# A five-layer graph network on one core: first layer summed per basis, last norm's squares on ScalarE

## The chip, the cores and the metric

One core of a Trainium2 chip runs the whole kernel in one launch. The metric is device time in microseconds; each kernel's runs are given as a median with the lowest and the highest. In the profile PE is TensorE's matmul (PEld its weight loads), DVE is VectorE, ACT is ScalarE, POOL is GpSimd, SP is SyncE.

## The reference

3125 nodes with 128 features, 100000 edges sorted by destination. Four blocks of the form x = x + layer(relu(layernorm(x))) run one after the other; the third holds two layers, so there are five. The first and the last matter here:

```python
def _L0_gnn_ref(x, edge_norm, bases, w_comp, edge_src, edge_dst, edge_type):
    W = jnp.einsum('rb,bio->rio', w_comp, bases)          # 8 relations, 4 bases
    msg = x[edge_src] * edge_norm[:, None]
    seg = edge_type * N + edge_dst
    agg = jax.ops.segment_sum(msg, seg, num_segments=R * N)
    out = jnp.einsum('rni,rio->no', agg.reshape(R, N, -1), W)
...
    out = mean @ W_rel.T + b_rel + x[:res_size] @ W_root.T    # the last layer
    norm = jnp.linalg.norm(out, axis=-1, keepdims=True)
    return out / jnp.maximum(norm, 1e-12)
```

The second layer is a weighted neighbour mean with one matrix, the third and fourth are means per relation with ten relations, which come from an argmax over edge features.

## The kernel before, in words

Nodes lie in 25 blocks of 128 (`NB`; the last has 53). Edges lie in 784 tiles of 128 (`NT`), two tiles to a group (`GT`), 392 groups (`NG`). The layers are passes k = 0 to 4. Passes 0, 2 and 3 gather rows: GpSimd runs one indirect DMA a tile (L538, `gather`) into a ring of eight groups (`RING`), with indices that ScalarE stages for it (L690); passes 1 and 4 multiply by an adjacency matrix or use sums that pass 3 has made.

A group of pass 0 on TensorE (`pe_group`) is: for each tile the 128 x 128 messages as weights against a one-hot of 112 columns (L946), which is 8 relations x a window of 14 destination nodes (`WIN`), each hit scaled by the edge's weight; for each tile a count per edge type of ten (L953); for each tile 350 columns of adjacency, kept for pass 1 (L970); and 25 columns that carry adjacency sums over (L975). Two PSUM banks alternate (`BANKS`).

VectorE makes the one-hots three groups ahead (`LAG`, `dve_build`). For every tile: the key one-hot of 112 (L1327, equal and multiply in one operation; `key` is type x 14 + place in the window), and the adjacency one-hot of 350 (L1345). Every four groups (`HALF`), for eight tiles at once: `n_oh` (place, L1315) and `t_oh` (type of ten, L1318). `dve_add` adds a finished bank into a ring of window sums (L1361: 8 + 1 slices of 14).

The work of pass 0 is written out as 24 groups (`HEAD`) and then a loop of 23 turns, one for a block of nodes, each with 16 groups (`BODY`), on VectorE (L1551), TensorE (L1053) and ScalarE (L785). A block is finished inside the loop: in turn 1 VectorE copies its nine sums of 128 out of the ring and clears them (`take`, L614 and L617), folds in turn 3 (L1385, L1388), and normalizes in later turns; in turn 5 TensorE multiplies the eight relation sums by eight weights `wts` (`pe_products`, L1007) and transposes the counts (L1008). Two blocks are left over for the end of the pass. `dve_mix` makes the eight weights from four bases and the coefficients `comp`, in 32 operations behind the first eight groups.

Counted in the built program, VectorE's loops have 283 instructions in pass 0, 295 in pass 2 and 251 in pass 3.

Two waits set the order in a turn of pass 0: VectorE's add of group g waits for TensorE's group g, and TensorE's group g + 2 waits for that add:

```python
            pe.wait_ge(oh_ready, g + (gi * (NG + LAG) + 1))
            pe.wait_ge(acc_done, g + (gi * NG + 1))
...
            dve.wait_ge(seg_done, g + (gi * NG + RING + 1))

            dve.wait_ge(acc_done, g + (gi * NG + BANKS))
```

At the tail (`dve_last`, `pe_last`) 25 blocks of the last layer come in sets of four (`SLOTS`): TensorE multiplies (L1123, and L1074 for adjacency chunks), VectorE adds a block's product (L1489) and makes its square sum (L1491), ScalarE takes the square roots of a set (L838), VectorE inverts and scales into x (L1497, L1498, L1501), SyncE stores.

## Time and profile before

| | us |
|---|---|
| median of 3 runs | 3404.73 |
| lowest, highest | 3398.09, 3411.97 |
| the profiled execution | 3414.79 |
| its span, first to last instruction | 3413.0 |
| TensorE, VectorE, ScalarE, GpSimd busy | 2457.0, 2094.2, 1557.6, 2298.0 |
| mean granted clock of TensorE | 0.817 |

By stage: loads and sorting to about 84 us; pass 0 to 1151; its end and pass 1 to 1320; pass 2 to 2330; pass 3 to 3361; the tail to 3413. TensorE's share of the span, 72%, is a mean over stages that differ: it is nearly always busy in pass 0 and two thirds busy in passes 2 and 3.

How to read it: "idle before" an operation names what ended the idle time. "issue" there means that nothing the profile shows released the engine. A row with x4 or x16 joins operations of one kind that follow each other; its time is from the first one's start to the last one's end.

### The profile page before, as it was taken

Reading aid. Unit: us, or ns where it says so; the run is one execution under the profiler, and the core shown is the slowest. Engines: PE = TensorE matmul, PEld = TensorE weight load, DVE = VectorE, ACT = ScalarE, POOL = GpSimd, SP = SyncE. Lnnn points to the kernel's source line nnn. Section 1 sums busy time; section 2 is a strip of 40 time slices with the busy share of each in tenths; the row PEclk is TensorE's granted clock in tenths of the full one; section 3 lists DMA queues with packets and bytes.
Section 4 is the critical chain, followed back from the end, with each engine's and each line's share of the span. In section 5 each row is a group of like instructions: output and inputs, shape, how many; then the busy total and the mean of one; then the engine's idle time right before and its main releaser. Section 6 shows DMA issues by size and latency. Waiting matters only on the chain.

```text
span 3413.0 us, 70217 instructions
## 1 busy us (share of the span) xinstructions
PE 2457.0 (72%) x11640; PEld 1743.4 (51%) x11641; DVE 2094.2 (61%) x7308; ACT 1557.6 (46%) x4317; POOL 2298.0 (67%) x2379
## 2 busy tenths in 40 slices
PE   0888888898998997666666666665656666666565
PEld 0666666666666544444444444543444444444443
DVE  7766676767767524566666666664355555555556
ACT  1655655656655314666666666661122222222222
POOL 4677777777777203777777777774777777777770
PEclk9999999999999996677777777775576777777776
DMA  3455555555566782222222222221212122112111
GB/s 122 88 108 107 105 106 105 104 105 106 108 133 134 175 286 63 53 54 54 54 54 54 54 54 53 54 54 47 53 53 53 52 52 53 52 52 52 53 52 25
DMA packets 279216, 272.90 MB, mean 80 GB/s; under 512 B 203798, under 2 KB 220704, under 8 KB 278816
## 3 DMA queue, kind: packets, MB, share of 16 engines
q0 software_dynamic: 75264, 154.29, 20.8%
q1 hardware_dynamic: 203680, 116.24, 13.3%
q14 instruction: 256, 2.10, 0.2%
q8 instruction: 16, 0.26, 0.0%
HBM read 203.75 MB, written 66.61 MB: 79 GB/s over the span
## 4 chain that ended last, share of the span: by engine, by line
PE 35%; POOL 25%; issue 21%; DMA 8%; DVE 6%; ACT 2%; DVEq 1%; ACTq 1%; POOLq 0%; SPq 0%; PEldq 0%
POOL work L538 25%; PE bank L970 15%; PE bank L946 9%; DMA work<-node_table,stage 8%; PE bank L1147 4%; PE bank L1011 2%; PE bank L975 2%; PE bank L1007 1%; PE bank L953 1%; DVE agg L614 1%; PE bank L1074 1%; DVE agg L1414 1%; ACT stage L690 1%; DVE work L1327 0%; DVEq L654 0%
## 5 line engine op out<-in xcount | busy, mean ns | idle before, releaser
L538 POOL DMA_INDIRECT work<-node_table,stage x2352 | 2287.1, 972 | 1035.0 <-issue 835.5
L946 PE MATMUL bank<-work 128*128 128x140 f32 (+1 forms) x4704 | 1154.7, 365 | 754.7 <-DMA work<-node_table,stage 328.1
L946 PEld LDWEIGHTS bank<-work 128*128 128x128 f32 x4704 | 840.0, 236 | 1020.7 <-issue 462.9
L970 PE MATMUL bank<-agg 128*128 128x350 f32 (+1 forms) x2352 | 826.0, 464 | 0.0
L1329 DVE TENSOR_SCALAR work<-iota,key 128x140 f32<-128x140 f32 x1580 | 409.4, 300 | 351.2 <-issue 276.3
L665 ACT ACTIVATE agg<-iota,agg 128x128 f32<-128x128 f32 x1580 | 540.2, 390 | 170.0 <-issue 129.7
L683 ACT ACTIVATE agg<-bank 128x350 f32 x784 | 372.2, 475 | 523.1 <-PE bank L975 290.3
L1361 DVE TENSOR_TENSOR agg<-agg,bank 128x140 f32 (+1 forms) x1176 | 335.7, 285 | 401.0 <-PE bank L946 379.3
L970 PEld LDWEIGHTS bank<-agg 128*128 128x128 f32 (+1 forms) x2352 | 370.2, 171 | 118.9 <-issue 6.6
L675 ACT ACTIVATE agg<-agg,cols 128x256 f32<-128x256 f32 (+1 forms) x790 | 401.6, 508 | 29.5
L690 ACT ACTIVATE stage<-src 128x4 int32 (+1 forms) x588 | 115.4, 196 | 649.1 <-PE bank L946 647.6
L1345 DVE TENSOR_SCALAR agg<-iota,agg,weight 128x350 f32<-128x350 f32 x790 | 344.5, 478 | 75.8 <-PE bank L975 59.2
L1327 DVE TENSOR_SCALAR work<-iota,key,weight 128x112 f32<-128x112 f32 x790 | 240.9, 358 | 206.6 <-issue 121.4
L1348 DVE TENSOR_SCALAR agg<-iota_h,agg 128x350 bf16<-128x350 f16 x790 | 236.3, 341 | 0.0
L1414 DVE SCALAR_TENSOR_TENSOR agg<-bank,inv,agg 128x128 f32<-128x128 f32 (+1 forms) x500 | 175.3, 351 | 75.2 <-DVE agg L1414 11.6
L975 PEld LDWEIGHTS bank<-agg,ident 128*128 128x128 f32 x782 | 148.9, 195 | 101.7 <-issue 32.9
L1074 PE MATMUL bank<-agg 128*128 128x512 bf16 (+1 forms) x504 | 160.6, 440 | 10.6 <-DVE hb L1459 10.6
L1011 PE MATMUL bank<-wts,agg 128*128 128x128 f32 (+1 forms) x1000 | 157.3, 327 | 4.9 <-DVE agg L1385 4.9
L1011 PEld LDWEIGHTS bank<-wts,agg 128*128 128x128 f32 (+1 forms) x1000 | 150.3, 235 | 7.2 <-issue 5.9
L1147 PE MATMUL bank<-agg,hb 128*128 128x512 f32 (+3 forms) x350 | 144.8, 564 | 6.2 <-ACT agg L846 6.2
L711 ACT ACTIVATE cols<-f_mv,cols 128x1 f32<-128x1 f32 (+1 forms) x75 | 22.0, 293 | 228.8 <-DVE f_mv L1428 177.4
L975 PE MATMUL bank<-agg,ident 128*128 x782 | 124.6, 247 | 0.8
(167 smaller groups left out, 1500.5 us busy)
## 6 DMA issues: line engine op xcount, KB each, us to landing
adjacency_weights<-agg SPq DMA_DIRECT2D x245, 240.0 KB
agg<-adjacency_weights SPq DMA_DIRECT2D x30, 1280.0 KB, 5.9
work<-node_table,stage POOLq DMA_INDIRECT x2352
agg<-in_logits SPq DMA_DIRECT2D x1, 3920.0 KB, 15.3
node_table<-work SPq DMA_DIRECT2D x48, 64.0 KB
out<-x SPq DMA_DIRECT2D x6, 256.0 KB
node_table<-hb SPq DMA_DIRECT2D x4, 320.0 KB
agg<-adjacency_weights SPq DMA_DIRECT2D x5, 132.5 KB, 2.5
```

What stands on the lines that cost most here:

```text
L538: return pool.indirect_dma_start(dst, None, table, bass.IndirectOffsetOnAxis(ap=index, axis=0))
L665: act.activation(dist[:, j, :], iota[:, 0:P], ACT.Abs, bias=neglo[:, bass.ds(GT * g + j, 1)]).then_inc(dist_ready, 1)
L675: act.activation(lo, dist[:, :, :], ACT.Relu, bias=ones, scale=-1.0).then_inc(lo_ready, 1)
L683: act.activation(to, bank[2 + u % BANKS][:, 0:NB * WIN].rearrange("p (b n) -> p b n", n=WIN), ACT.Copy).then_inc(placed, 1)
L946: last = pe.matmul(ps[:, 0:n], msg[:, s, :], oh[:, s % (OHRING * GT), 0:n], start=(j == 0), stop=(j == GT - 1))
L970: last = pe.matmul(pa, lo, a, start=(j == 0), stop=(j == GT - 1 and carry is None))
L975: last = pe.matmul(first, ident[:, :], abuf[:, :, before, bass.ds(carry, 1)], start=False, stop=True)
L1011: last = pe.matmul(bank[5 + r // 4][0:m, (r % 4) * F:(r % 4 + 1) * F], S[:, r, 0:m], wts[:, r, :], start=True, stop=True)
L1147: last = pe.matmul(bank[0][:, 0:w], hb[0:m, a, :], pieces[0:m, p, i, 0:w], start=(a == 0), stop=(a == NB - 1))
L1329: last = dve.tensor_scalar(o, iota[:, 0:n], key[:, c], None, ALU.is_equal)
L1345: last = dve.tensor_scalar(a_oh_w[:, s, :], iota[:, 0:NB * WIN], akey[:, c], weight[:, c], ALU.is_equal, ALU.mult)
L1361: dve.tensor_tensor(win, win, ps[:, 0:slices * WIN].rearrange("p (r n) -> p r n", n=WIN), ALU.add).then_inc(acc_done, 1)
```

## The change

The sums of pass 0 are kept per basis instead of per relation, since the layer's output is the sum over bases of (sum over edges of weight x comp[type, basis] x row) times that basis. So the one-hot of a tile has 4 x 14 = 56 columns, not 112, and holds weight x comp instead of weight. VectorE makes it for eight tiles at a time, every four groups: a one-hot of the type (`t8_oh`, 64), times `comp` (`picked`, 256), summed over the types (`coef`, 32), times the weight (32), and spread over `n_oh` (`oh_b`, 448). The steps wait for each other on a semaphore of VectorE's own (`coef_step`). The eight key one-hots of these four groups go, as do the weights' mix from the fast path and four of the eight products of a block, which now use `basis`. The ring's slices fall from nine to five, so a take copies 640 elements instead of 1152 and an add 70 instead of 126. `key` holds the type alone.

At the tail VectorE only adds (L1529 of the changed kernel), and ScalarE makes each block's square sum with an activation that accumulates (L854), then the square roots as before.

VectorE's loop in pass 0 has 252 instructions, in pass 2 295 and in pass 3 251 as before. GpSimd's and SyncE's instructions stand as they stood.

```diff
@@ pe_group
-            gi, n = GATHER[k], RELS[k] * WIN
+            gi, n = GATHER[k], SUMS[k] * WIN
...
-                last = pe.matmul(ps[:, 0:n], msg[:, s, :], oh[:, s % (OHRING * GT), 0:n],
-                                 start=(j == 0), stop=(j == GT - 1))
+                hot = (oh_b[:, u // HALF, s % (HALF * GT), :] if k == 0 else
+                       oh[:, s % (OHRING * GT), 0:n])
+                last = pe.matmul(ps[:, 0:n], msg[:, s, :], hot, start=(j == 0), stop=(j == GT - 1))
@@ pe_products
-                for r in range(R0):
-                    pe.matmul(bank[5][0:m, 0:F], S[:, r, 0:m], wts[:, r, :], start=(r == 0), stop=(r == R0 - 1))
+                for r in range(NBASES):
+                    pe.matmul(bank[5][0:m, 0:F], S[:, r, 0:m], basis[:, r, :], start=(r == 0),
+                              stop=(r == NBASES - 1))
@@ dve_build
+                dve.tensor_tensor(t8_oh[:, :, :], iota[:, 0:R0].unsqueeze(1).broadcast_to([P, tiles, R0]),
+                                  key[:, bass.ds(GT * g, tiles)].unsqueeze(2).broadcast_to([P, tiles, R0]),
+                                  ALU.is_equal).then_inc(coef_step, 1)
...
+                dve.wait_ge(coef_step, g + 1)
+                coef_on(dve.tensor_tensor(picked[:, :, :, :],
...
+                                              [P, tiles, NBASES, R0]), ALU.mult), 2)
+                coef_on(dve.tensor_reduce(coef[:, :, :], picked[:, :, :, :], X, ALU.add), 3)
+                coef_on(dve.tensor_tensor(coef[:, :, :], coef[:, :, :],
...
+                                              [P, tiles, NBASES]), ALU.mult), 4)
+                dve.tensor_tensor(oh_b[:, h, :, :].rearrange("p s (c n) -> p s c n", n=WIN),
+                                  n_oh[:, h, :, :].unsqueeze(2).broadcast_to([P, tiles, NBASES, WIN]),
+                                  coef[:, :, :].unsqueeze(3).broadcast_to([P, tiles, NBASES, WIN]),
+                                  ALU.mult).then_inc(oh_ready, HALF)
...
-                if WEIGHTED[k]:
-                    last = dve.tensor_scalar(o, iota[:, 0:n], key[:, c], weight[:, c], ALU.is_equal, ALU.mult)
@@ dve_last
-                        link(dve.scalar_tensor_tensor(y, bank[Y_BANKS[b % len(Y_BANKS)]][0:m, 0:F],
-                                                      invdeg[0:m, b:b + 1], y, ALU.mult, ALU.add))
-                        dve.tensor_tensor_reduce(out=dist[0:m, 0, :], in0=y, in1=y, scale=1.0, scalar=0.0,
-                                                 op0=ALU.mult, op1=ALU.add,
-                                                 accum_out=rstd[0:m, b:b + 1]).then_inc(y_ready, 1)
+                        dve.scalar_tensor_tensor(y, bank[Y_BANKS[b % len(Y_BANKS)]][0:m, 0:F],
+                                                 invdeg[0:m, b:b + 1], y, ALU.mult, ALU.add).then_inc(y_ready, 1)
@@ ScalarE's tail
-                act.wait_ge(y_ready, b1)
+                for b in range(b0, b1):
+                    m = rows(b)
+                    act.wait_ge(y_ready, b + 1)
+                    act.activation(ring_w[0:m, b * F:(b + 1) * F], h2[0:m, b, :], ACT.Square,
+                                   accum_out=rstd[0:m, b:b + 1]).then_inc(squared, 1)
+                act.wait_ge(squared, b1)
                 act.activation(rstd[:, b0:b1], rstd[:, b0:b1], ACT.Sqrt).then_inc(norm_ready, 1)
@@ pass 0's start
-                if k == 0 and r == 0:
-                    dve_mix(dve)
```

VectorE in turn 1 of pass 0's loop, before: the take (COPY), the one-hots for four groups and the first key one-hots, the adjacency one-hots, the add. `agg`, `work` and `cols` are pools of memory that hold the sums, the one-hots and a column of zeros.

```order
L614 COPY agg<-agg 128x1152
L617 COPY agg<-cols 128x9x128
...
L1315 TENSOR_TENSOR n_oh<-iota,local 128x112
...
L1318 TENSOR_TENSOR t_oh<-iota,type 128x80
...
L1327 TENSOR_SCALAR work<-iota,key,weight 128x112
...
L1345 TENSOR_SCALAR agg<-iota,agg,weight 128x350
...
L1361 TENSOR_TENSOR agg<-agg,bank 128x9x14
```

The same turn of the changed kernel:

```order
L627 COPY agg<-agg 128x640
L630 COPY agg<-cols 128x5x128
...
L1339 TENSOR_TENSOR t_oh<-iota,key 128x64
...
L1343 TENSOR_TENSOR n_oh<-iota,local 128x112
...
L1346 TENSOR_TENSOR t_oh<-iota,type 128x80
...
L1352 TENSOR_TENSOR agg<-t_oh,comp 128x256
...
L1356 TENSOR_REDUCE coef<-agg 128x32
...
L1357 TENSOR_TENSOR coef<-coef,weight 128x32
L1360 TENSOR_TENSOR work<-n_oh,coef 128x448
...
L1385 TENSOR_SCALAR agg<-iota,agg,weight 128x350
...
L1401 TENSOR_TENSOR agg<-agg,bank 128x5x14
```

The chain for all eight tiles now stands between the take and the add of turn 1 (and in every fourth turn after it), where the key one-hots of one group stood; the turns between have only adjacency one-hots and the add.

ScalarE at the tail of the changed kernel, whose place held only the square roots (L838) before:

```order
L854 ACTIVATE agg,rstd<-work 128x128 x4
L857 ACTIVATE rstd<-rstd 128x4
```

Each set of four blocks now has four activations of 128 x 128 ahead of its square root, seven sets in all with the last one's single block.

## Rows read from the trace of the kernel before

**Rows 1.** One stretch: busy us (instructions) by engine, clock, DMA.

```profile
170.00:1290.00 1120.00, 1010.88 (x5041) 703.46 (x5042) 726.56 (x2377) 605.00 (x1712) 702.38 (x712) 0.97 0.61 130
```

**Rows 2.** POOL's groups, 200-1100, 2400-3300: busy us, mean ns, idle.

```profile
L538 POOL DMA_INDIRECT work<-node_table,stage x661 | 652.8, 988 | 249.0 <-issue 188.8 <-ACT stage L690 60.2
...
L538 POOL DMA_INDIRECT work<-node_table,stage x721 | 681.4, 945 | 219.7 <-issue 196.0 <-ACT stage L690 23.8
```

**Rows 3.** POOL's waits, 200-1100, 1360-2300: total us, times, longest.

```profile
POOL work L538 <- ACT stage L690: 60.2, 51, 2.8
...
POOL work L538 <- ACT stage L690: 20.4, 67, 0.3
```

**Rows 4.** Waits 200-1100, then DVE's 1400-2300, 2400-3300.

```profile
DVE work L1327 <- issue: 102.4, 58, 4.8
PE bank L946 <- issue: 90.8, 98, 1.7
...
DVE work L1329 <- issue: 167.6, 66, 5.5
...
DVE work L1329 <- issue: 91.3, 57, 2.0
```

**Rows 5.** Timeline 583-596: start us, us, operation, [idle before].

```profile
588.53 0.62 DVE L1327 TENSOR_SCALAR work<-iota,key,weight 128x112 f32<-128x112 f32 x2 [4.82 <-issue]
...
590.93 0.27 DVE L1361 TENSOR_TENSOR agg<-agg,bank 128x126 f32 x1
...
591.30 0.67 PE L946 MATMUL bank<-work 128*128 128x112 f32 x4 [1.03 <-issue]
...
592.61 0.82 DVE L617 COPY agg<-cols 128x1152 f32 x1 [0.15 <-DVE agg L614]
...
594.92 0.28 DVE L1361 TENSOR_TENSOR agg<-agg,bank 128x126 f32 x1
...
595.31 0.67 PE L946 MATMUL bank<-work 128*128 128x112 f32 x4 [1.70 <-issue]
```

**Rows 6.** Timeline of PE just behind it.

```profile
597.83 1.18 PE L946 MATMUL bank<-work 128*128 128x112 f32 x4
...
601.17 2.03 PE L1007 MATMUL bank<-wts,agg 128*128 128x128 f32 x16
```

**Rows 7.** DVE's groups, 200-1100, then 0-84.

```profile
L1327 DVE TENSOR_SCALAR work<-iota,key,weight 128x112 f32<-128x112 f32 x660 | 201.6, 358 | 179.6 <-issue 102.4 <-PE bank L953 73.5 <-DVE agg L1388 3.8
L1361 DVE TENSOR_TENSOR agg<-agg,bank 128x126 f32 x331 | 91.5, 276 | 15.5 <-PE bank L953 15.5
...
L1800 DVE TENSOR_TENSOR local<-agg 128x784 f32<-128x784 f32 x1 | 1.0, 976 | 0.0
```

**Rows 8.** Timeline, start and end of the first pass.

```profile
91.92 0.94 POOL L538 DMA_INDIRECT work<-node_table,stage  x1 [18.05 <-ACT stage L690]
...
1146.84 0.68 PE L946 MATMUL bank<-work 128*128 128x112 f32 x4
...
1149.00 0.68 PE L946 MATMUL bank<-work 128*128 128x112 f32 x4
```

**Rows 9.** Timeline before the first pass, 48 to 50 us.

```profile
48.82 8.32 DVE L1302 TENSOR_TENSOR agg<-agg 128x7840 bf16<-128x7840 f32 x1
49.03 8.94 POOL L538 DMA_INDIRECT work<-node_table,stage  x1 [0.30 <-issue]
```

**Rows 10.** Timeline 3387-3393; groups: DVE 3381-3413, ACT 200-1100.

```profile
3387.94 2.07 PE L1123 MATMUL bank<-agg,hb 128*128 128x128 f32 x8
...
3391.33 2.07 PE L1123 MATMUL bank<-agg,hb 128*128 128x128 f32 x8
...
3392.36 0.21 ACT L838 ACTIVATE rstd<-rstd 128x4 f32<-128x4 f32 x1 [4.26 <-DVE rstd L1491]
...
L1491 DVE CUSTOM_DVE_ANT_0 agg<-work 128x128 f32<-128x128 f32 x24 | 7.0, 292 | 0.8
...
L665 ACT ACTIVATE agg<-iota,agg 128x128 f32<-128x128 f32 x658 | 225.1, 390 | 54.9 <-issue 54.9
```

More of the change, by code:

```diff
@@ L60 @@
 RELS = [R0, 1, R2, R2, 1]
+SUMS = {0: NBASES, 2: R2, 3: R2}
 WEIGHTED = [True, True, False, False, False]
@@ L119, in graph_layers @@
         msg = work[:, NB * F:NB * F + RING * GT * F].rearrange("p (s f) -> p s f", f=F)
-        oh = work[:, NB * F + RING * GT * F:].rearrange("p (s c) -> p s c", c=R2 * WIN)
+        oh_w = work[:, NB * F + RING * GT * F:]
+        oh = oh_w.rearrange("p (s c) -> p s c", c=R2 * WIN)
+        oh_b = oh_w[:, 0:2 * HALF * GT * NBASES * WIN].rearrange("p (h s c) -> p h s c", h=2, c=NBASES * WIN)
         g_msg = work[:, 0:F]
@@ L124, in graph_layers @@
         n_oh = sb("n_oh", [P, 2, HALF * GT, WIN], BF16)
+        t8_oh = sb("t8_oh", [P, HALF * GT, R0], BF16)
+        coef = sb("coef", [P, HALF * GT, NBASES])
         wts = sb("wts", [P, R2, F])
@@ L274, in graph_layers @@
         oh_ready = sem("oh_ready")
+        coef_step = sem("coef_step")
         seg_done = sem("seg_done")
@@ L309, in graph_layers @@
         y_ready = sem("y_ready")
+        squared = sem("squared")
         norm_ready = sem("norm_ready")
@@ L599, in graph_layers @@
         POOL_PREP = 9 + 2 * -(-NB // SLOTS)
+        OH0 = -(-(NG + LAG) // HALF) * HALF
+        oh_before = {0: 0, 2: OH0, 3: OH0 + NG + LAG}
         def take(engine, k, b):
-            n, q = RELS[k] + (k in COUNTS), GATHER[k] * NB
+            n, q = SUMS[k] + (k in COUNTS), GATHER[k] * NB
             slot = ring[:, 0:n, bass.ds(ring_place(b), P)]
@@ L1005, in pe_products @@
             if k == 0:
-                for r in range(R0):
-                    pe.matmul(bank[5][0:m, 0:F], S[:, r, 0:m], wts[:, r, :], start=(r == 0), stop=(r == R0 - 1))
-                last = pe.transpose(bank[7][0:m, 0:R2], S[0:R2, R0, 0:m], ident[0:R2, 0:R2])
+                for r in range(NBASES):
+                    pe.matmul(bank[5][0:m, 0:F], S[:, r, 0:m], basis[:, r, :], start=(r == 0),
+                              stop=(r == NBASES - 1))
+                last = pe.transpose(bank[7][0:m, 0:R2], S[0:R2, NBASES, 0:m], ident[0:R2, 0:R2])
             elif k in GATHER:
@@ L1320, in dve_build @@
                                   ALU.is_equal)
-            dve.wait_ge(seg_done, g + (gi * NG + RING - OHRING + 1))
-            for j in range(GT):
-                c = bass.ds(GT * g + j, 1)
-                o = oh[:, (slot * GT + j) % (OHRING * GT), 0:n]
-                if WEIGHTED[k]:
-                    last = dve.tensor_scalar(o, iota[:, 0:n], key[:, c], weight[:, c], ALU.is_equal, ALU.mult)
-                else:
-                    last = dve.tensor_scalar(o, iota[:, 0:n], key[:, c], None, ALU.is_equal)
-            last.then_inc(oh_ready, 1)
+                dve.wait_ge(coef_step, g + 1)
+                coef_on(dve.tensor_tensor(picked[:, :, :, :],
+                                          t8_oh[:, :, :].unsqueeze(2).broadcast_to([P, tiles, NBASES, R0]),
+                                          comp[:, :].rearrange("p (r c) -> p c r", c=NBASES).unsqueeze(1).broadcast_to(
+                                              [P, tiles, NBASES, R0]), ALU.mult), 2)
+                coef_on(dve.tensor_reduce(coef[:, :, :], picked[:, :, :, :], X, ALU.add), 3)
+                coef_on(dve.tensor_tensor(coef[:, :, :], coef[:, :, :],
+                                          weight[:, bass.ds(GT * g, tiles)].unsqueeze(2).broadcast_to(
+                                              [P, tiles, NBASES]), ALU.mult), 4)
[3 more added lines that the diff above has]
+                                  ALU.mult).then_inc(oh_ready, HALF)
+            if k != 0:
+                dve.wait_ge(seg_done, g + (gi * NG + RING - OHRING + 1))
+                for j in range(GT):
+                    last = dve.tensor_scalar(oh[:, (slot * GT + j) % (OHRING * GT), 0:n], iota[:, 0:n],
+                                             key[:, bass.ds(GT * g + j, 1)], None, ALU.is_equal)
+                last.then_inc(oh_ready, 1)
             if k not in BUILDS:
@@ L1357, in dve_add @@
             ps = bank[u % BANKS]
-            slices = RELS[k] + (k in COUNTS)
+            slices = SUMS[k] + (k in COUNTS)
             win = ring[:, 0:slices, bass.ds(place, WIN)]
@@ L1540, in dve_gather_pass @@
             if gi:
-                dve.wait_ge(oh_ready, gi * (NG + LAG))
+                dve.wait_ge(oh_ready, oh_before[k])
             for g in range(LAG):
@@ L1609, in dve_fast @@
             mark(dve.scalar_tensor_tensor(akey[:, 0:NT], hi_f, float(WIN), local[:, 0:NT], ALU.mult, ALU.add))
-            mark(dve.scalar_tensor_tensor(key[:, 0:NT], type8_f, float(WIN), local[:, 0:NT], ALU.mult, ALU.add))
+            mark(dve.tensor_copy(key[:, 0:NT], type8_f))
             for t in (neglo, akey, key, local, type10, weight):
```

13 lines of the change are left out of this document (9 added, 4 removed).

## Prediction

> **What bounds the kernel now.** I read the table by stage first, then the first layer's pass by engine, then the tail. In the first layer's loop TensorE is busy 1010.9 of 1120 us at a granted clock of 0.97 [rows 1]; the other three engines have much more room. GpSimd shows who sets the pace: its 661 gathers between 200 and 1100 us take 652.8 us with 249.0 us between them, so 901.8 / 661 = 1.364 us each, or 43.7 us for a block of 32 [rows 2]. One gather and the usual step to the next need 0.988 + 0.30 = 1.288 us. The rest is waiting: 51 gathers wait for ScalarE's index staging, 60.2 us together [rows 3], and staging waits for TensorE. In the first ten-relation pass the same wait never exceeds 0.3 us [rows 3]: there GpSimd paces, here TensorE does.
>
> TensorE in turn loses 90.8 us in that window before L946 [rows 4], 90.8 / 900 x 43.7 = 4.4 us a block. The reader finds the place in one block's return [rows 5]: VectorE starts its first operation at 588.53, after 4.82 us idle with "issue" as the releaser, so nothing that it waits for is late: its instruction stream is. TensorE uses up the two banks, then waits for VectorE's adds (590.93, 594.92) and is idle 1.03 and 1.70 us before its groups at 591.30 and 595.31. Right behind that its clock drops to the lower of the two levels (1.2 GHz): the L946 quartet at 597.83 takes 1.18 instead of 0.67 us [rows 5, 6]. VectorE's long waits on "issue" stand in the two passes whose loops have 283 and 295 instructions (up to 4.8 and 5.5 us); in the third, of 251, the longest is 2.0 [rows 4].
>
> **The change, part by part.**
> *The loop's length.* VectorE's first loop falls from 283 to 252 instructions, one more than the loop that returns without the stall. I take the stall at the return as gone.
>
> *VectorE's build.* Per four groups eight key one-hots go, 8 x 0.358 = 2.86 us [rows 7]. New are five operations in a chain. The nearest row is the 784-element two-source operation, 0.976 us [rows 7], against 0.276 for the add of 126: about 0.16 us plus 1.06 ns an element. So 64, 256, 256 (the reduce), 32 and 448 elements cost 0.23, 0.43, 0.43, 0.19 and 0.63, together 1.91 us, and four waits on its own semaphore at 0.15 (the idle time before L617 [rows 5]) make 2.5. The bounds are 1.9 (waits hidden) and 3.4 (each wait 0.4); either way VectorE's load does not grow. But the work comes in a lump: the turn that also takes a block now has 0.8 + 0.15 + 0.5 (copies of 640 for 1152 elements), 0.4 (the other two one-hots), 2.5, then 0.9 and 0.25 for L1345 and the add: 5.5 us against 3.99 between the two adds before (590.93 to 594.92). Queued behind it is that turn's add, and TensorE, two banks on, waits for it: 1 to 3 us at this one place, where the two stalls together were 2.73.
>
> *TensorE.* The 56-column one-hots: between nothing (each still loads the same 128 x 128 of messages as weights) and a third of the quartet's 0.67 [rows 5], 0.2 us a group; I take 0.05, 0.8 a block, nearer the lower end. Products: sixteen records of L1007 take 2.03 us [rows 6], eight fewer give 1.0 us a block. A block therefore needs 43.7 - 0.8 - 1.0, less 1.2 for a low-clock group that is no longer there (3.34 us from 597.83 to 601.17, against 2.16 from 1146.84 to 1149.00 [rows 8]) and less about 2 of the 4.4 us of stalls: 38.7 us. GpSimd needs 32 x 1.288 = 41.2. **GpSimd becomes the pace**; what TensorE gains beyond that is cover, and the weights that VectorE no longer mixes (32 operations) lie inside it too.
>
> *The sum for the first pass.* The first gather that TensorE must make room for starts at 91.92, the last group of TensorE at 1149.00, so with its 2.1 it ends at 1151.1 [rows 8]. 767 steps, from this 17th gather to the 784th, of 1.288 us from 92.4 (half a microsecond later, since the first one-hots are a longer chain) reach 1080.3; its end, landing and group add 5: 1085. That is -66 us.
>
> *What the gathers pay.* Two-source VectorE work holds up a gather: the one issued at 49.03 took 8.94 us beside an 8.32 us TENSOR_TENSOR, where 0.94 is usual [rows 9]. For short operations the rows give less: gathers average 988 ns here and 945 in the second ten-relation pass [rows 2], 0.043 x 32 = 1.4 us a block, beside some 7.2 us of two-source work a block (sixteen adds of 0.276, eight one-hots of about 0.25, L617's 0.82), or 0.19 us per microsecond. The change adds 4 x (0.23 + 0.43 + 0.19 + 0.63) = 5.9 us of such work and removes about 1.3: +4.6 x 0.19 = 0.9 us a block, 20 us over 23 blocks. Bounds: nothing, and the full length, 106 us. I take 16, since the shrinking key one-hots give a little back.
> The Trainium skill (GPSIMD Engine Reference, Specifications) says that GpSimd shares its SBUF interfaces with VectorE and contends with operations of two SBUF inputs. Row and rule agree on the long operation; taken at full length for the short ones too, the rule is the second rival below.
>
> *Leftover waits* of GpSimd, where the lump and the products meet: 0 to 20, I take 4. First pass: -66 + 16 + 4 = **-46 us**.
>
> *End of the pass.* Two takes and two sets of products stand alone after the last group: 2 x 0.9 for the copies, 2 x 0.9 for the products: **-3.5** (bounds 2 and 5).
>
> *Tail.* VectorE paces it: ScalarE's square root of one set of four blocks comes 4.26 us after the last one, 4.5 with its own 0.21 [rows 10]. The square sums leave VectorE: 25 x 0.292 = 7.3 us at most. Under it lies TensorE at the lower clock, whose sets start 3.39 us apart (3387.94 and 3391.33 [rows 10]), about 3.5 per four blocks against 4.5 now. ScalarE is idle there; a 128 x 128 activation costs it 0.39 [rows 10], 1.6 per four blocks, but it now sits between VectorE's sum and the square root. So (4.5 - 3.5) x 6 less half a microsecond: **-5.5** (0 to -7).
>
> **Sum:** -46 - 3.5 - 5.5 = -55 against the profiled execution's 3414.8, 3360. That execution lies 10.1 us above the median of the runs, 3404.7; against the median the change gives **3350 us**.
>
> **Rivals.**
> 1. *The return still stalls.* For it: 252 is one more than anything shown to be free on VectorE. Against: that is far nearer 251 than 283. TensorE then stays the pace: -0.8 - 1.0 a block, the lump's extra 1.5 partly given back: -17 to -40 in the pass, with the ends -26 to -49, so about 3365. The Trainium skill (Advanced Engine Details and Errata, ISA Cache) gives an engine two lines of 256 instructions. By that 252 instructions touch two lines at most, wherever they begin; the free loop of 251 agrees.
> 2. *Gathers pay in full.* Each microsecond of two-source work is a gather's microsecond: +4.6 us a block where I took 0.7. For it the 8.94 us gather [rows 9], against it the gathers at 988 ns beside the adds. A block is then 41.2 + 4.6 = 45.8, above today's 43.7: +2.1 x 23 = +48, less 9 at the ends. Half of it, 43.5, is no change in the pass: 3395 to 3445. At a third it gives 3375.
> 3. *The clock stays low: slower.* A group gives TensorE less to do, and the lump stalls it once a block. Where it comes out of that stall at the lower level, it may stay there. A group at 1.2 GHz takes 3.34 us [rows 6] against GpSimd's 2.58, so +0.76. The place is the groups behind the take; a block has 41.9 - 38.7, about 3 us, of room, that is four groups of sixteen. It decides from some eight groups in sixteen at the lower level: 8 x 0.76 - 3 = 3 us a block, 70 us in all, which takes back the whole gain; with all sixteen, +212 us. Against it: today TensorE comes out of its low stretch within one or two groups, and 0.97 is the mean [rows 1].
> 4. *The square sums on ScalarE* make a longer path at the tail: it gives 5.5 back and no more, within the range.
>
> **How the numbers follow.** The forecast has 0.68, with its own range 3328 to 3372 (gathers that pay nothing and no leftover waits, to gathers at a third of their bound). Rival 1 has 0.08, at 3355 to 3380; rival 2 has 0.12, from 3375 up; rival 3 has 0.05. Another 0.07 is a gain larger than I count: gathers that get faster as the key one-hots go, down to the 945 ns of the last pass [rows 2], 0.043 x 784 = 34 us more: 3300 to 3328. For 8 in 10 the range is **3318 to 3390**. About 0.5%, 17 us, is what a measurement of this kernel can tell from no change: faster means under 3388. From the cases: faster 0.87 (forecast, rival 1, a third of rival 2, the larger gain), no change 0.08, slower 0.05.
>
> **What would show it.** Right: GpSimd's waits for index staging in the first pass fall from 60.2 us to a few; VectorE's longest wait on "issue" before its first operation of a block falls under 1 us; TensorE idle before its first matmul of a group with a gather as the releaser; the last group at 1095 to 1110; VectorE's operations in the tail about 3.5 us per four blocks. Wrong: a wait of 3 to 5 us at the return (rival 1); gathers that average over 1.05 us (rival 2); a granted clock under 0.85 in the pass (rival 3). If the pass ends near 1085 the gathers paid nothing.

## The result, and the profile after

The changed kernel took 3367.24 us (median of 4 runs, 3364.52 to 3369.86) against 3407.77 for the kernel before in the same comparison: a ratio of 0.9884, 95% interval 0.9869 to 0.9899, 40.5 us less. 3350 was forecast, in a range of 3318 to 3390. The two profiled executions, 3414.79 and 3368.57 us, are 46.2 us apart; the steps below are told between these two.

The page of the changed kernel, its head and its instruction queue (queue, kind: packets, MB, share), and behind it the instruction queue of the kernel before:

```profile
span 3366.7 us, 69058 instructions
...
PE 2459.5 (73%) x11394; PEld 1752.1 (52%) x11441; DVE 2011.5 (60%) x6931; ACT 1568.6 (47%) x4367; POOL 2307.5 (69%) x2379
...
q14 instruction: 35, 0.29, 0.0%
...
q14 instruction: 256, 2.10, 0.2%
```

TensorE and GpSimd are as busy in all as before, in a span that is 46.3 us shorter. The instruction queue moved 256 packets (2.10 MB) before; it moves 35 now.

The first pass by engine (170 to 1240 us: busy us and instructions of PE, PEld, DVE, ACT and POOL, then clock, DMA share and GB/s), and GpSimd's gathers in the first pass and the first ten-relation pass (200 to 1050 and 1350 to 2250 us: busy us, mean ns, idle before):

```profile
170.00:1240.00 1070.00, 976.66 (x4791) 684.15 (x4791) 657.95 (x2077) 599.62 (x1693) 703.49 (x709) 0.95 0.68 134
...
L547 POOL DMA_INDIRECT work<-node_table,stage x648 | 643.3, 993 | 207.8 <-issue 182.0 <-ACT stage L703 25.8
...
L547 POOL DMA_INDIRECT work<-node_table,stage x703 | 687.0, 977 | 214.2 <-issue 187.7 <-ACT stage L703 26.5
```

A gather of the first pass came every 1.364 us [rows 2]; now every (643.3 + 207.8) / 648 = 1.313. The idle time shrank, the gathers did not (988 to 993 ns). The clock is no higher than before (0.97 [rows 1]).

The waits of the first pass, 200 to 1050 us (us in total, times, longest):

```profile
POOL work L547 <- issue: 182.0, 594, 1.2
...
PE bank L967 <- issue: 39.2, 62, 1.1
...
POOL work L547 <- ACT stage L703: 25.8, 54, 3.1
DVE agg L1385 <- issue: 25.4, 20, 2.0
PE bank L967 <- DMA work<-node_table,stage: 23.3, 23, 3.4
```

GpSimd's wait for the staging falls from 60.2 to 25.8 us, of which 54 x 0.30 = 16 are the usual step: 10 are left, where 60.2 - 51 x 0.30 = 45 were [rows 3]. VectorE's longest wait on "issue" is 2.0 us, not 4.8, and TensorE loses 39 us on "issue" where it lost 91 [rows 4]; instead it waits 23 us for gathers. The rows of before go on to 1100 us; up to 1050 they have 56.6 for the 60.2 and 85.2 for the 91, which changes none of this. GpSimd paces, as forecast.

The ends of the first pass, and the start of the next gathers:

```profile
91.76 0.94 POOL L547 DMA_INDIRECT work<-node_table,stage  x1 [17.91 <-ACT stage L703]
...
1098.55 0.94 PE L967 MATMUL bank<-work 128*128 128x56 f32 x4
1098.64 0.94 POOL L547 DMA_INDIRECT work<-node_table,stage  x1 [0.30 <-issue]
...
1110.05 0.63 PE L967 MATMUL bank<-work 128*128 128x56 f32 x4
...
1278.65 0.94 POOL L547 DMA_INDIRECT work<-node_table,stage  x1 [179.07 <-issue]
```

The same places in the kernel before, where they are not in [rows 8]:

```profile
1138.79 1.04 POOL L538 DMA_INDIRECT work<-node_table,stage  x1 [0.30 <-issue]
...
1322.31 0.94 POOL L538 DMA_INDIRECT work<-node_table,stage  x1 [182.49 <-issue]
```

The last gather starts 40.2 us earlier, the last group 39.0 (1149.00 [rows 8] to 1110.05), the next pass's first gather 43.7. In both kernels TensorE starts its last group some ten us behind the last gather's start: 10.2 before, 11.4 now.

VectorE's new operations, 200 to 1050 us (busy us, mean ns):

```profile
L1360 DVE TENSOR_TENSOR work<-n_oh,coef 128x448 f32<-128x448 bf16 x81 | 50.6, 625 | 8.5
L1352 DVE TENSOR_TENSOR agg<-t_oh,comp 128x256 f32<-128x256 bf16 x81 | 48.7, 601 | 0.0
L1356 DVE TENSOR_REDUCE coef<-agg 128x32 f32<-128x256 f32 x81 | 34.0, 420 | 2.8
...
L1339 DVE TENSOR_TENSOR t_oh<-iota,key 128x64 bf16<-128x64 f32 x81 | 17.5, 215 | 0.0
...
L1357 DVE TENSOR_TENSOR coef<-coef,weight 128x32 f32<-128x32 f32 x81 | 16.2, 200 | 9.9
```

The tail, timeline:

```profile
3340.65 2.07 PE L1144 MATMUL bank<-agg,hb 128*128 128x128 f32 x8
...
3341.48 1.63 DVE L1529 SCALAR_TENSOR_TENSOR work<-bank,invdeg,work 128x128 f32<-128x128 f32 x4
...
3343.58 0.21 ACT L857 ACTIVATE rstd<-rstd 128x4 f32<-128x4 f32 x1
...
3344.04 2.07 PE L1144 MATMUL bank<-agg,hb 128*128 128x128 f32 x8
...
3346.97 0.21 ACT L857 ACTIVATE rstd<-rstd 128x4 f32<-128x4 f32 x1
```

TensorE's sets follow each other in 3.39 us as before, and now ScalarE's square roots do too (3343.58, 3346.97), where they were 4.5 apart [rows 10]: VectorE no longer paces the tail. From the last gather's start to the end it is 74.1 us against 80.1 before.

### The profile page after: what moved, and what is told of

Same layout as the page of the kernel before. It is cut to its first block, busy times and chain, and to the rows that moved or that the text cites. A ratio compares the mean times of both kernels' runs of the same rounds, so it can differ in the third digit from the quotient of the medians.

```text
span 3366.7 us, 69058 instructions
## 1 busy us (share of the span) xinstructions
PE 2459.5 (73%) x11394; PEld 1752.1 (52%) x11441; DVE 2011.5 (60%) x6931; ACT 1568.6 (47%) x4367; POOL 2307.5 (69%) x2379
## 4 chain that ended last, share of the span: by engine, by line
PE 27%; POOL 23%; issue 19%; DMA 15%; DVE 9%; ACT 2%; DVEq 2%; ACTq 2%; POOLq 0%; SPq 0%; PEldq 0%
POOL work L547 23%; DMA work<-node_table,stage 14%; PE bank L990 10%; PE bank L967 7%; PE bank L1168 4%; DVE agg L1454 3%; PE bank L1032 1%; PE bank L995 1%; DVEq L667 1%; DMA adjacency_weights<-agg 1%; ACT stage L703 1%; PE bank L973 1%; PE bank L1095 1%; ACTq L667 1%; DVE agg L1388 1%
## 5 line engine op out<-in xcount | busy, mean ns | idle before, releaser
L967 PE MATMUL bank<-work 128*128 128x140 f32 (+1 forms) x4704 | 1167.7, 367 | 699.9 <-DMA work<-node_table,stage 357.6
L967 PEld LDWEIGHTS bank<-work 128*128 128x128 f32 x4704 | 860.5, 241 | 973.8 <-issue 442.4
L990 PE MATMUL bank<-agg 128*128 128x350 f32 (+1 forms) x2352 | 851.3, 476 | 0.0
L1401 DVE TENSOR_TENSOR agg<-agg,bank 128x140 f32 (+1 forms) x1176 | 315.0, 268 | 504.2 <-PE bank L967 458.5
L990 PEld LDWEIGHTS bank<-agg 128*128 128x128 f32 (+1 forms) x2352 | 378.7, 174 | 124.5 <-issue 12.3
L1388 DVE TENSOR_SCALAR agg<-iota_h,agg 128x350 bf16<-128x350 f16 x790 | 226.0, 327 | 0.0
L1095 PE MATMUL bank<-agg 128*128 128x512 bf16 (+1 forms) x458 | 146.9, 435 | 16.8 <-DVE hb L1499 10.7
L1012 PE MATMUL bank<-ident,agg 128*128 128x128 f32 (+1 forms) x50 | 23.4, 469 | 121.5 <-ACT agg L711 121.5
```

Source lines behind the costliest of these rows:

```text
L967: last = pe.matmul(ps[:, 0:n], msg[:, s, :], hot, start=(j == 0), stop=(j == GT - 1))
L990: last = pe.matmul(pa, lo, a, start=(j == 0), stop=(j == GT - 1 and carry is None))
L1401: dve.tensor_tensor(win, win, ps[:, 0:slices * WIN].rearrange("p (r n) -> p r n", n=WIN), ALU.add).then_inc(acc_done, 1)
```

## The experiments

The prediction's theory, made sharper by one row, VectorE's wait in the first ten-relation pass of the changed kernel (1350 to 2250 us):

```profile
DVE work L1368 <- issue: 101.9, 65, 1.9
```

That pass's loop has 295 instructions in both kernels, and its stall at the return is gone too: the longest wait on "issue" fell from 5.5 [rows 4] to 1.9 us. So length alone can't be it. **Theory A**: the stall comes from where a loop lies in VectorE's instruction stream (the order of its instructions in the built program), and it alone made TensorE the pace of the first pass. **Theory B**: the shorter loop and the lighter work did it. The runs came in three groups of four, each on one chip with the kernel before beside them; medians are compared within a group. Before stood at 3416.53, 3419.68 and 3417.73 us in the three.

### The kernel before, moved by 40 instructions (b_shift)

```diff
+            for q in range(40):
+                dve.memset(pad_col[:, q:q + 1], 0.0)
+
             dve.wait_ge(x_loaded, 16 * 2)
```

> The kernel before, with 40 one-column memsets put on VectorE ahead of its first wait for the input, and nothing else: every loop of VectorE lies 40 instructions later. Theory A (the stall at a loop's return comes from where the loop lies in VectorE's instruction stream, and it is what made TensorE the pace of the first pass): the 4.8 us wait at the return goes, instruction packets fall from 256 to about 35, GpSimd's waits for index staging fall from 60 us to 10 to 30, and the time falls by 25 to 45 us without any of the change's savings in work. Theory B (the length of 252 instructions, or the lighter work, is what counts): the loop is still 283 long and does the same work, so packets stay near 256 and the time within 5 us of before.

3364.68 us (3362.89 to 3366.75) against 3416.53: ratio 0.9846, interval 0.9827 to 0.9865. The packets, VectorE's wait on "issue", the staging waits and the gathers of this run (200 to 1050 us):

```profile
q14 instruction: 36, 0.29, 0.0%
...
DVE work L1328 <- issue: 94.1, 63, 2.0
...
POOL work L539 <- ACT stage L691: 12.8, 39, 1.2
...
L539 POOL DMA_INDIRECT work<-node_table,stage x660 | 649.7, 984 | 202.0 <-issue 189.2 <-ACT stage L691 12.8
```

Forty idle operations that do nothing but move the program give 52 us, more than the 25 to 45 that were expected and more than the whole change. Theory A holds, and for the prediction's explanation by 252 instructions there is no room: this loop has 283.

### The changed kernel with a longer loop (a_long), and moved (a_stall, a_stall2, a_stall3)

In turn 8 of the loop (12 increments, 30 in a_stall2 and a_stall3), and, but for a_long, ahead of the first wait as above (65 memsets, 50 in a_stall3):

```diff
+                    if k == 0 and b is not None and u == 8:
+                        for _ in range(12):
+                            dve.sem_inc(pad_sem, 1)
...
+            for q in range(65):
+                dve.memset(pad_col[:, q:q + 1], 0.0)
```

> The changed kernel, with 12 semaphore increments that nobody waits for in turn 8 of VectorE's first loop (263 instructions): control for the next run. Theory A: the loop still lies well, no stall at the return, time within 5 us of the changed kernel, packets about 35. Theory B by length: 263 is above 256, so the stall comes back and the time rises by 20 us or more.

3363.63 us (3357.42 to 3367.01) against 3416.53, 35 packets: 263 instructions stall no more than 252. It is also the changed kernel with nothing but idle increments added, and stands 53 us under before, where the changed kernel stands 40 to 43 under.

> The same, with 65 one-column memsets ahead of VectorE's first wait as well, so that the loops lie 65 instructions later. Theory A: the stall of about 3 us comes back in the first pass and in the first ten-relation pass, packets rise to about 250, and the time rises by 15 to 35 us over the control: what is left of the gain is the lighter work. In the first ten-relation pass, which GpSimd paces, the stall costs nothing; if it was the missing stall that made its gathers 5 ns longer in the changed kernel (971 to 976 ns), they are back at 971. Theory B: no difference from the control.

3358.83 us (3348.10 to 3373.91) against 3416.53. Of the two stalls that were expected only the ten-relation pass's came back (146 packets), and the time did not rise by the expected 15 to 35. The place was missed for the first loop; the gathers of the ten-relation pass were shorter, told below.

> The changed kernel with 30 semaphore increments in its first loop (281 instructions) and 65 memsets ahead, so that this loop, and only this one, ends past the next boundary of its instruction stream: the earlier try (263 and 65) fell short by a few instructions, and its stall came back in the ten-relation pass alone. Theory A: packets near 146, a wait of about 3 us at each return in the first pass, and because the lighter work leaves TensorE 2 to 3 us of room in a block, only part of it shows: 0 to 30 us over the changed kernel; the place of before in the sum is then stall plus heavier work together. If it costs 40 us or more, the stall alone was the whole difference.

3372.87 us (3364.76 to 3375.38) against 3419.68; 37 packets, no stall: missed again, with the loop 281 long. (Its longest wait on "issue", 4.3 us, lies in turn 8, where the increments are, and not at the return.)

> The changed kernel with 30 semaphore increments in its first loop (281 instructions) and 50 memsets ahead instead of 65, which had put the loop's first instruction just behind a boundary and so left it in three pieces of 128. Theory A: now four pieces hold it, the wait of about 3 us at the return is back in the first pass (and in the first ten-relation pass, where it costs nothing), packets rise to about 256. If the lighter work covers it, the time is within 10 us of the changed kernel (41 to 55 us under before); if the stall alone was the difference, it is within 15 us of before. Theory B: no difference from the changed kernel, packets near 36.

3403.07 us (3392.01 to 3423.01, 12 runs) against 3417.73: ratio 0.9965, interval 0.9949 to 0.9981. Here the stall is back (waits of 200 to 1050 us):

```profile
q14 instruction: 258, 2.11, 0.2%
...
DVE agg L1387 <- issue: 100.5, 40, 6.6
...
POOL work L549 <- ACT stage L705: 45.2, 57, 3.6
```

258 packets, 6.6 us the longest wait on "issue", and GpSimd's waits for staging at 45.2 us, 28 without the usual step. The same 281 instructions lie 15 places earlier than in a_stall2 and cost about 30 us more. Both kernels have the same column of memory for the memsets, so it is not where the other tiles lie in memory. At 14.7 us under before it is just within the 15 that were to mean that the stall alone is the difference. The places of the runs decide by their remainder modulo 128 (the index of the loop's first instruction in VectorE's built program; runs that are not named have the places of the changed kernel or of b_shift, but for a_dup):

| loop | length | first instruction (modulo 128) | stall |
|---|---|---|---|
| first pass, before; a_stall3 | 283; 281 | 431 (47); 435 (51) | yes |
| first pass, b_shift; b_shift110_tail | 283 | 471 (87); 541 (29) | no |
| first pass, after; a_long; a_stall; a_stall2; a_wide65 | 252; 263; 263; 281; 252 | 385 (1); 385 (1); 450 (66); 450 (66); 450 (66) | no |
| ten-relation, before; a_stall; a_stall3 | 295 | 1081 (57); 1080 (56); 1083 (59) | yes |
| ten-relation, b_shift110_tail; a_wide65 | 295 | 1191 (39); 1069 (45) | yes |
| ten-relation, after; b_shift; a_long; a_stall2 | 295 | 1004 (108); 1121 (97); 1015 (119); 1098 (74) | no |

All rows fit pieces of 128 instructions whose boundaries lie at a remainder a little above 60 (59 stalls, 66 does not): a loop that touches four pieces stalls at each return, one that touches three does not. 281 to 295 instructions touch four only when they begin a little ahead of a boundary. By this fit a loop of 252 can never touch four, so the change could not have missed; but that is luck of the size, and the ten-relation pass's loop lost its stall only because the code ahead of it got shorter. The packets agree: each loop that stalls adds some 110 packets, five for each of its 22 returns. The Trainium skill (Advanced Engine Details and Errata, ISA Cache) gives two lines of 256 instructions; by that, loops of 283 and 295 would touch a third line only from starts in the last 40 or so ahead of one remainder modulo 256, and the starts 431 and 1081 (175 and 57 modulo 256) lie 118 apart and both stall. The runs decide for pieces half that size.

What the lighter work is worth follows from the four corners, against before: stall and old work 0; stall and new work -14.7 (a_stall3); no stall and old work -51.9 (b_shift); no stall and new work -42.9 (the changed kernel again, below; -40.5 in the result, -52.9 in a_long). About 6 of the 14.7 and of the 42.9 are the tail by the traces. With the stall the lighter work gives some 15 us; without it, from a gain of 1 us to a loss of 11, by the run that is taken.

### The changed kernel again, and before moved with the tail alone (a_again, b_shift_tail)

> The changed kernel once more, beside the next three on one chip. It should stand 40 to 53 us under before, and within 10 us of the shifted kernel before (3365 us where before had 3416): if theory A holds, the change's lighter work is worth nothing in the first pass beyond the place of its loop. If the lighter work counts, it is 15 us or more under the shifted kernel's time.

3376.82 us (3366.32 to 3378.71) against 3419.68: ratio 0.9870, interval 0.9850 to 0.9889. It stands as far under before as expected, 43 us, and b_shift stood 52 under: the lighter work adds nothing.

The other run has b_shift's edit and, of the change, only the two pieces at the tail:

```diff
-                        dve.tensor_tensor_reduce(out=dist[0:m, 0, :], in0=y, in1=y, scale=1.0, scalar=0.0,
...
+                    act.activation(ring_w[0:m, b * F:(b + 1) * F], h2[0:m, b, :], ACT.Square,
+                                   accum_out=rstd[0:m, b:b + 1]).then_inc(squared, 1)
```

> The kernel before with its loops 40 instructions later, and the change's tail alone (ScalarE makes the last norm's square sums): sums per relation stay. If the tail is worth 6 us (its length in the two traces, 80.1 and 74.1 us from the last gather) and the sums per basis nothing or less, this is the fastest so far: 6 us under the shifted kernel, 55 to 60 under before, and 3 to 15 under the changed kernel. If the sums per basis do help, the changed kernel is faster than this one.

3364.61 us (3363.40 to 3367.89): ratio 0.9831, interval 0.9815 to 0.9848. It keeps the sums per relation and is 12 us faster than the changed kernel on the same chip. The tail's part, 3 us against b_shift by the two distances to before, is smaller than the 6 of the traces, but the comparison is across chips; in its own trace it is 4 (from the last gather's start to the end 75.8 us, 79.8 in b_shift). Sums per basis, in the first pass without a stall, are no gain, and here a loss. How large a loss is not settled: on the first chip a_long, which has sums per basis and the tail, is 1 us faster than b_shift, which has neither.

### What could make the loss: the clock (a_wide, a_take2) and two-source work (a_dup)

A stretch of the changed kernel's first pass, timeline, and the same stretch by 4 us (first column of numbers TensorE's busy us; the last three are clock, DMA share and GB/s):

```profile
1004.45 0.67 PE L967 MATMUL bank<-work 128*128 128x56 f32 x2 [2.00 <-DMA work<-node_table,stage]
...
1007.96 1.08 PE L967 MATMUL bank<-work 128*128 128x56 f32 x4
...
1011.88 1.08 PE L967 MATMUL bank<-work 128*128 128x56 f32 x4
...
1013.66 0.94 POOL L547 DMA_INDIRECT work<-node_table,stage  x1 [3.12 <-ACT stage L703]
...
997.00:1001.00 4.00, 3.92 (x22) 2.78 (x21) 2.49 (x9) 2.98 (x9) 3.00 (x4) 1.00 1.27 112
1001.00:1005.00 4.00, 0.98 (x4) 0.80 (x4) 0.83 (x2) 1.73 (x7) 3.09 (x4) 0.83 0.90 299
1005.00:1009.00 4.00, 4.00 (x14) 2.82 (x14) 3.20 (x10) 1.03 (x4) 3.08 (x4) 0.50 0.74 181
1009.00:1013.00 4.00, 4.00 (x15) 2.85 (x14) 1.33 (x6) 1.62 (x6) 1.24 (x2) 0.50 0.47 97
...
1017.00:1021.00 4.00, 4.00 (x14) 2.87 (x14) 1.06 (x4) 1.65 (x6) 1.06 (x2) 0.54 0.45 95
1021.00:1025.00 4.00, 4.00 (x24) 3.00 (x24) 3.58 (x12) 2.95 (x8) 2.86 (x3) 1.00 0.47 94
```

A gather lands late, just ahead of 1004.45, behind a burst of transfers (a DMA share of 1.27, where the pass has 0.68). TensorE, busy for 0.98 us of the four from 1001 to 1005, comes back at the lower clock (0.50, 1.2 GHz) and stays there for some 16 us: a quartet takes 1.08 us instead of 0.63, a group 3.92 (1007.96 to 1011.88) instead of 2.1, and GpSimd waits 3.12 us for it. From 170 to 1080 us the granted clock is 0.95, in b_shift 0.99. So it is in all traces without a stall in the first pass: 0.99 in the five whose matmuls have 112 columns, 0.94 to 0.98 in the seven with 56. The changed kernel's row:

```profile
170.00:1080.00 910.00, 826.58 (x4333) 607.90 (x4333) 601.80 (x1873) 564.00 (x1599) 688.48 (x694) 0.95 0.65 114
```

The row of b_shift:

```profile
170.00:1080.00 910.00, 842.75 (x4599) 615.56 (x4598) 668.09 (x2178) 574.14 (x1628) 694.28 (x706) 0.99 0.72 116
```

Experiment a_wide gives TensorE its 112 columns back (the second copy lands in columns that nobody reads; the sums are the same):

```diff
-                hot = (oh_b[:, u // HALF, s % (HALF * GT), :] if k == 0 else
+                hot = (oh_b[:, u // HALF, s % (HALF * GT), :].unsqueeze(1).broadcast_to([P, 2, n]) if k == 0 else
                        oh[:, s % (OHRING * GT), 0:n])
-                last = pe.matmul(ps[:, 0:n], msg[:, s, :], hot, start=(j == 0), stop=(j == GT - 1))
+                out = ps[:, 0:2 * n].rearrange("p (w n) -> p w n", w=2) if k == 0 else ps[:, 0:n]
+                last = pe.matmul(out, msg[:, s, :], hot, start=(j == 0), stop=(j == GT - 1))
```

> The changed kernel with each one-hot of 56 columns streamed twice by TensorE in the first pass (the second copy goes to columns that nobody uses), so a matmul has 112 columns again and nothing else is different. In the changed kernel's trace TensorE spent 99 us of the first pass at the lower clock, in the shifted kernel before 24. If the shorter matmuls are what kept it there, the lower level falls to under 50 us, the gathers lose their waits (under 5 us) and the time falls by 5 to 12 us, though TensorE has more to do. If the clock has another cause, the time is the same or up to 10 us longer (0.1 us a group at most).

3366.05 us (3362.26 to 3370.08) against 3376.82 for a_again and 3419.68 for before: more work on TensorE, 11 us less by the medians. The two kernels' times overlap, and so do the intervals of their ratios (0.9819 to 0.9856, 0.9850 to 0.9889).

The stretch's row and GpSimd's waits in a_wide:

```profile
170.00:1080.00 910.00, 819.09 (x4363) 589.70 (x4362) 605.24 (x1888) 565.80 (x1605) 697.47 (x697) 0.99 0.72 115
...
POOL work L547 <- ACT stage L703: 14.6, 48, 0.3
```

From the row of the clock, 0.99, and the row of the waits below it: GpSimd's 48 waits for staging have 14.6 us, their usual 0.30 each. That matmuls of 112 columns go with a clock of 0.99 is shown by the twelve traces; that the clock is what the 11 us are is not. The profiled execution of a_again, which is the fastest of its four (3366.32), has 0.98; the other three, at 3376.8 to 3378.7, have a lower mean clock over the whole run (0.796 to 0.806 against 0.813), but no trace. And a_long, with 56 columns, a clock of 0.97 and a ratio of 0.9844 against a_wide's 0.9837, is as fast. The start of the last gather of the first pass in a_again, a_wide and a_long, in this order, and the gathers of a_long (200 to 1050 us):

```profile
1094.53 0.95 POOL L547 DMA_INDIRECT work<-node_table,stage  x1 [0.31 <-issue]
...
1093.59 1.14 POOL L547 DMA_INDIRECT work<-node_table,stage  x1 [0.31 <-issue]
...
1089.87 0.94 POOL L548 DMA_INDIRECT work<-node_table,stage  x1 [0.30 <-issue]
...
L548 POOL DMA_INDIRECT work<-node_table,stage x656 | 645.7, 984 | 205.8 <-issue 192.0 <-ACT stage L704 13.8
```

Between the traces of a_again and a_wide the pass differs by 1 us, and a_long ends it 4 us before a_wide, at the lower mean clock.

The first guess at the cause of the low stretches was the lump of turn 1:

```diff
-                if u == 1 and k not in TAKEN_BY_ACT:
+                if u == (2 if k == 0 else 1) and k not in TAKEN_BY_ACT:
```

> The changed kernel with the first pass's take in turn 2 instead of turn 1, so that VectorE's copies and the chain for eight one-hots no longer fall into one turn. If the lump of that turn is what stalls TensorE and sends its clock to the lower level, the granted clock of 170 to 1240 us rises from 0.95 to 0.98 or more, GpSimd's waits for staging fall from 26 us to under 18 (594 usual steps apart), and the time falls by 3 to 10 us. If the lump was covered, nothing changes (within 3 us).

3371.01 us (3368.81 to 3385.72) against 3416.53: not faster than a_long beside it, and its profile has the lowest mean clock of all profiled runs, 0.792, with 0.94 in the first pass where 0.98 or more was to show the lump as the cause. The guess fell.

> The changed kernel with VectorE's last two-source operation of every four groups (448 elements, 0.63 us) issued once more into memory that nobody reads: 2.5 us more of such work in a block. By the share that the prediction used (0.19 us of gather for one of two-source work) the first pass's gathers grow from about 997 to 1012 ns and the pass by 11 us; at full length they grow to 1075 ns and the pass by 58 us; if two-source work of this length costs them nothing, they stay within 5 ns.

The second issue of the operation:

```diff
+                if not isinstance(g, int) or g:
+                    dve.wait_ge(dup_step, g)
+                dve.tensor_tensor(wts.rearrange("p r f -> p (r f)")[:, 0:HALF * GT * NBASES * WIN].rearrange(
+                                      "p (s c n) -> p s c n", c=NBASES, n=WIN),
...
+                                  ALU.mult).then_inc(dup_step, HALF)
```

3372.68 us (3367.07 to 3376.11) against 3417.73, and the first pass's gathers in this run (200 to 1050 us):

```profile
L548 POOL DMA_INDIRECT work<-node_table,stage x651 | 651.7, 1001 | 199.4 <-issue 183.1 <-ACT stage L704 16.3
```

The changed kernel's, from a_again:

```profile
L547 POOL DMA_INDIRECT work<-node_table,stage x651 | 650.8, 1000 | 201.2 <-issue 186.0 <-ACT stage L703 15.2
```

1001 against 1000 ns: 2.5 us more of two-source work a block cost the gathers nothing that can be seen. That rules out the rival that took such operations in full (1075 ns). The prediction's 0.19 (1012 ns) is not ruled out by this pair, since the same work has 984 ns in a_long, 993 in the changed kernel and 1000 in a_again; but a_long has all of the change's two-source work, and its gathers are no longer than b_shift's (984), so 0.19 is more than that run shows. Why the changed kernel's gathers are longer than b_shift's (993 to 1000 against 984) stays open.

### The two fastest (b_shift110_tail, a_wide65)

In the first traces whose ten-relation loop stalls (before, a_stall), that pass's gathers were 972 and 974 ns from 1350 to 2250 us, in those without the stall 977 to 980. Two kernels were made for that: b_shift_tail with 110 memsets instead of 40 (b_shift110_tail), and a_wide with 65 (a_wide65).

```diff
+            for q in range(110):
+                dve.memset(pad_col[:, q:q + 1], 0.0)
```

> The kernel before with 110 memsets ahead instead of 40 and the change's tail. By the boundaries that the runs so far give, its first loop lies in three pieces (no stall) and the loop of the first ten-relation pass in four (stall of 2.8 us). That pass is paced by GpSimd, and its gathers were 972 ns in the two runs with the stall and 977 to 979 in the others: if the stall is the cause, they are 972 here and the time is 3 to 5 us under the kernel shifted by 40 with the same tail (3364.6 where before had 3419.7). Packets near 146. If it is not, the time is the same within 3 us.

> The changed kernel with each one-hot streamed twice, and 65 memsets ahead, so that the loop of the first ten-relation pass stalls (as with 65 before) and the first loop does not. If both effects add, 3 to 5 us under the kernel with one-hots streamed twice (3366.1 where before had 3419.7), lower clock in the first pass under 30 us, packets near 146.

3356.85 us (3355.82 to 3358.57), ratio 0.9825, interval 0.9811 to 0.9840; and 3352.55 us (3350.52 to 3355.58), ratio 0.9813, interval 0.9798 to 0.9828, both against 3417.73. Where 3 to 5 us were expected from the stall in the ten-relation pass, the distances to before grew by 5.8 (from b_shift_tail) and by 11.6 (from a_wide), both across chips; the second is more than that pass's gathers give. The gathers of the ten-relation pass (1350 to 2250 us) in the first:

```profile
L540 POOL DMA_INDIRECT work<-node_table,stage x706 | 686.7, 973 | 215.1 <-issue 188.9 <-ACT stage L692 26.2
```

The instruction queue and the same gathers in a_wide65:

```profile
q14 instruction: 146, 1.20, 0.1%
...
L548 POOL DMA_INDIRECT work<-node_table,stage x709 | 684.5, 965 | 216.0 <-issue 199.9 <-ACT stage L704 16.2
```

973 and 965 ns against 977 in the changed kernel; 784 of them make 3 and 9 us. a_wide65 is the fastest of all: 65 us under before, some 25 more than the change gave. Its times lie 4 us under those of b_shift110_tail, without touching them, but by the traces not through the first pass's gathers (999 to 981 ns): through the end of that pass and the ten-relation pass.

## Why the prediction was right or wrong, step by step

- **What bounds the kernel: right.** The stall at the return made TensorE the pace, and GpSimd paces once it is gone; b_shift shows it with nothing else changed.
- **"The loop's length", "I take the stall at the return as gone": the outcome held, the reason failed.** Not 252 against 251, but the place modulo 128. Rival 1 set length against length too, so it asked the wrong question; the 295-instruction loop that stalled and then didn't was the first sign.
- **VectorE's chain: nearly right.** 1.91 us were forecast for the five; they take 0.215 + 0.601 + 0.420 + 0.200 + 0.625 = 2.06. The product over bases and types was undersized (0.43). (The two rows behind the line give a fixed part of 0.14 us, not 0.16; it changes little.)
- **TensorE needs 38.7 a block, GpSimd 41.2: right in order, too sure in size.** The forecast dropped the low-clock group; instead there are more of them at times, 3.92 us each where 3.34 was taken. That is rival 3 in small, and its place was another: in the stretch shown a late gather starts them, and moving the take (a_take2) did not end them. It did not take back the gain. What it costs is not settled: 11 us by a_again and a_wide, nothing by a_long.
- **The first pass: -46 forecast, -39.0 measured at the last group.** Up to the last gather the sum held (1100 forecast from 1080 + 16 + 4, 1098.64 measured), though by other parts: of the gathers' 16 us 4 came true (5 ns on 767), of the waits' 4 some 11 (9.6 us in 850), and the rest is the step, 0.305 us and not 0.30. The last group then came 11.4 us behind the last gather's start where about 3 were taken. That term was undersized from the start: the kernel before has 10.2 there (1138.79 to 1149.00), with several groups still to do behind the last gather. At most the last microsecond or so is left for the lower clock that TensorE had been at until just before (a quartet of 0.94 us at 1098.55).
- **End of the pass: right**, -4.7 for -3.5. **The ten-relation pass:** 0 was forecast, but its gathers went from 972 to 977 ns as its stall left, which for 784 of them is +3.9 us. **Tail: right**, -6.1 for -5.5.
- Together -46 instead of -55 between the profiled executions, and -40.5 between the medians: the time was right to 17 us, and that is in part luck: the gain was put down to lighter work and a shorter loop, and the code's place alone gives all of it and more (-51.9 in b_shift), while the lighter work with the stall put back gives 14.7 (a_stall3).

## What to carry to other kernels

Before a restructured loop is credited with a gain, move the old one: a few dozen idle instructions ahead of it tell in one run whether the work or the code's place was measured. An "issue" wait of 4.7 us and more at each return of a loop, where some 2 us are the longest otherwise, with a hundred and more packets on the instruction queue for each such loop, is the sign to look for, and shifting the code was the cheapest cure here. When TensorE gets less to do, look at the clock before the sum is made: with half the columns it was 0.94 to 0.98, with all of them 0.99. And run the changed kernel more than once, on more than one chip, before a difference of 10 us is explained: the same work stood 40 to 53 us under before.

## What the runs showed of the hardware that was not expected

- A VectorE loop of 281 to 295 instructions stalls at each return or not at all, by its start modulo 128: the longest wait on "issue" is 4.7 to 6.6 us in loops that stall and about 2 in the same loops elsewhere, where no increments were added; five packets an iteration come with the stall.
- Streaming every one-hot twice did not make the kernel slower: 11 us faster than a_again by the medians, as fast as a_long, with the granted clock of the first pass at 0.99 (0.95 in the changed kernel's trace, 0.98 and 0.97 in those two). What halving the columns costs in time through the clock is not shown.
- The ten-relation pass, which GpSimd paces, was faster with a stall of VectorE in it: gathers of 965 to 976 ns in the five traces with the stall, 977 to 980 in those without. What of VectorE's timing does that was not tried.
- One more two-source operation of 448 elements every four groups left the gathers at 1001 ns (1000 in a_again), though a gather beside an 8.32 us one took 8.94 [rows 9].
